# Two-layer attention block, 8 cores: which engine makes the first rests, what the first deviation reads, and which queue brings the parameters

## The edit

VectorE makes all eight rests of x in the prologue and the rests of the first k and q weights; GpSimd makes none of these, and begins the rests of the first two v weights when VectorE is through (`first_split`). The deviation is taken from the PSUM bank itself, and the mean is copied to SBUF later. The four parameter loads go from SyncE's queue to ScalarE's, behind a wait for the first chunk of x. The scalings of `bias` and `obias` stand behind the first half's HI parts and the rest of the q weights.

```diff
@@ -155,6 +155,8 @@
         stage_ready = [sem(f"stage_ready{i}") for i in range(2)]
         stage_used = [sem(f"stage_used{i}") for i in range(2)]
         w_hi = sem("w_hi")
+        w_first_hi = sem("w_first_hi")
+        first_split = sem("first_split")
         w_ready = {n: sem(f"w_ready_{n}") for n in "qkvo"}
         acc_ready = [sem(f"acc_ready{c}") for c in range(KC)]
         acc_done = sem("acc_done")
@@ -248,10 +250,6 @@
                     sp.dma_start(acc[:, c, halves[half]], x[c * P:(c + 1) * P, halves[half]]).then_inc(acc_ready[c], 16)
             for n, (kind, pair) in enumerate(FIRST_W):
                 sp.dma_start(first_w(n).rearrange("p k m -> p (k m)"), w[pair, :, KINDS.index(kind), :]).then_inc(w_first[n], 16)
-            sp.dma_start(bias[:], b.rearrange("t p j -> p t j")).then_inc(params, 16)
-            sp.dma_start(gnw[:], gn[0]).then_inc(params, 16)
-            sp.dma_start(gnb[:], gn[1]).then_inc(params, 16)
-            sp.dma_start(obias[:], pb.rearrange("l p c -> p l c")).then_inc(params, 16)
             for n in range(2):
                 load_stage(sp, n)
 
@@ -507,19 +505,24 @@
 
                 nc.scalar.activation(raw[:, c, halves[half]], acc[:, c, halves[half]], ACT.Identity, bias=coef_b[:, c:c + 1], scale=coef_a[:, c:c + 1]).then_inc(x_ready[late(c)], 1)
 
-            def round_w(kind, pair, source):
-
-                nc.scalar.activation(w_tile(kind, pair, HI), source, ACT.Copy).then_inc(w_hi, 1)
+            def round_w(kind, pair, source, signal):
+
+                nc.scalar.activation(w_tile(kind, pair, HI), source, ACT.Copy).then_inc(signal, 1)
 
             def next_stage(n):
 
                 act.wait_ge(stage_used[n % 2], 1).then_inc(stage_used[n % 2], -1)
                 load_stage(act, n + 2)
 
+            act.wait_ge(acc_ready[0], 32)
+            act.dma_start(gnw[:], gn[0]).then_inc(params, 16)
+            act.dma_start(gnb[:], gn[1]).then_inc(params, 16)
+            act.dma_start(bias[:], b.rearrange("t p j -> p t j")).then_inc(params, 16)
+            act.dma_start(obias[:], pb.rearrange("l p c -> p l c")).then_inc(params, 16)
             for n, (kind, pair) in enumerate(FIRST_W):
 
                 act.wait_ge(w_first[n], 16)
-                round_w(kind, pair, first_w(n))
+                round_w(kind, pair, first_w(n), w_first_hi if n < 2 else w_hi)
 
             act.wait_ge(coef_ready, 1)
             for half in range(2):
@@ -544,7 +547,7 @@
                         if at == step:
 
                             act.wait_ge(stage_ready[n % 2], 16).then_inc(stage_ready[n % 2], -16)
-                            round_w(kind, pair, stage[n % 2][:])
+                            round_w(kind, pair, stage[n % 2][:], w_hi)
                     before = steps[layer][step]
                 for key in before + END_A:
                     take(layer, key)
@@ -629,15 +632,16 @@
 
                 dve.wait_ge(dve_own, 1).then_inc(dve_own, -1)
 
-            def group_mean():
+            def deviation():
 
                 dve.wait_ge(to_dve, 1).then_inc(to_dve, -1)
+                nc.vector.tensor_tensor(cvar[:], moments[:, :, 0], ps_m[bank[0, ("norm", "mean")]][:, 0:2 * KC].rearrange("p (c s) -> p c s", s=2)[:, :, 0],
+                                        ALU.subtract).then_inc(dve_own, 1)
+
+            def keep_group_mean():
+
                 n = bank[0, ("norm", "mean")]
-                own(nc.vector.tensor_copy(gmean[:], ps_m[n][:, 0:2 * KC].rearrange("p (c s) -> p c s", s=2)[:, :, 0]))
-                dve.sem_inc(small_free[n], 1)
-
-            def deviation():
-                nc.vector.tensor_tensor(cvar[:], moments[:, :, 0], gmean[:], ALU.subtract).then_inc(dve_own, 1)
+                nc.vector.tensor_copy(gmean[:], ps_m[n][:, 0:2 * KC].rearrange("p (c s) -> p c s", s=2)[:, :, 0]).then_inc(small_free[n], 1)
 
             def deviation_squared():
                 last_step()
@@ -663,7 +667,8 @@
                 last_step()
                 nc.vector.tensor_tensor(coef_b[:], gmean[:], coef_a[:], ALU.mult).then_inc(dve_own, 1)
                 last_step()
-                nc.vector.tensor_tensor(coef_b[:], gnb[:], coef_b[:], ALU.subtract).then_inc(coef_ready, 1)
+                own(nc.vector.tensor_tensor(coef_b[:], gnb[:], coef_b[:], ALU.subtract))
+                dve.sem_inc(coef_ready, 1)
 
             def split_first(half, c):
 
@@ -678,7 +683,14 @@
             def rest_x(layer, half, c, source):
 
                 dve.wait_ge(x_hi, hi_count(layer, half, c))
-                nc.vector.tensor_tensor(xs[:, LO, c, halves[half]], source[:, c, halves[half]], xs[:, HI, c, halves[half]].bitcast(F32), ALU.subtract).then_inc(x_split[half][1], 1)
+                part = 1 if layer else late(c)
+                nc.vector.tensor_tensor(xs[:, LO, c, halves[half]], source[:, c, halves[half]], xs[:, HI, c, halves[half]].bitcast(F32), ALU.subtract).then_inc(x_split[half][part], 1)
+
+            def rest_first_w(n):
+
+                kind, pair = FIRST_W[n]
+                dve.wait_ge(w_first_hi, n + 1)
+                nc.vector.tensor_tensor(w_tile(kind, pair, LO), first_w(n), w_tile(kind, pair, HI).bitcast(F32), ALU.subtract).then_inc(w_ready[kind], 1)
 
             nc.vector.memset(oscale[:, 0:1], 2.0 ** -0.5)
             own(nc.vector.memset(oscale[:, 1:2], 1.0))
@@ -690,23 +702,27 @@
                 channel_stats(2 * c)
                 channel_stats(2 * c + 1)
             channel_moments()
-            group_mean()
             deviation()
             deviation_squared()
             channel_variance()
+            keep_group_mean()
+            rest_first_w(0)
             group_variance()
 
             dve.wait_ge(params, 64)
             coefficients()
-            own(nc.vector.tensor_scalar(bias[:, :, 0], bias[:, :, 0], SCALE, None, ALU.mult))
-            own(nc.vector.tensor_scalar(obias[:, 0, :], obias[:, 0, :], oscale[:, 0:1], None, ALU.mult))
             for half in range(2):
                 for c in range(KC):
                     split_first(half, c)
-                for c in range(KC // 2, KC):
-
-                    dve.wait_ge(x_ready[1], 1).then_inc(x_ready[1], -1)
+                if half == 0:
+                    rest_first_w(1)
+                    own(nc.vector.tensor_scalar(bias[:, :, 0], bias[:, :, 0], SCALE, None, ALU.mult))
+                    own(nc.vector.tensor_scalar(obias[:, 0, :], obias[:, 0, :], oscale[:, 0:1], None, ALU.mult))
+                for c in range(KC):
+
+                    dve.wait_ge(x_ready[late(c)], 1).then_inc(x_ready[late(c)], -1)
                     rest_x(0, half, c, raw)
+            dve.sem_inc(first_split, 1)
             for layer in range(LAYERS):
                 before = []
                 for step in range(STEPS):
@@ -787,13 +803,7 @@
                                     pattern=[[per_group, P // per_group], [0, per_group]], channel_multiplier=-1).then_inc(const_ready, 1)
             own(nc.gpsimd.memset(power[:], -0.5))
             inverse_root()
-            for n, (kind, pair) in enumerate(FIRST_W[:2]):
-                rest_w(kind, pair, first_w(n))
-            for half in range(2):
-                for c in range(KC // 2):
-
-                    pool.wait_ge(x_ready[0], 1).then_inc(x_ready[0], -1)
-                    rest_x(0, half, c, raw)
+            pool.wait_ge(first_split, 1)
             for n, (kind, pair) in enumerate(FIRST_W[2:]):
                 rest_w(kind, pair, first_w(2 + n))
             for layer in range(LAYERS):
```

## The program it belongs to

```python
# layer 0, per image: group norm, 8-head self-attention over 1024 pixels, projection, residual
xn = ((xg - mean) * rsqrt(var + 1e-6)).reshape(b, c, t) * gn_w + gn_b     # 32 groups of 16 channels
qkv = einsum('oc,bct->bot', qkv_w, xn) + qkv_b
weight = softmax(einsum('bct,bcs->bts', q * scale, k * scale))
a = einsum('bts,bcs->bct', weight, v)
x = (x2 + einsum('oc,bct->bot', proj_w, a) + proj_b) / sqrt(2)
# layer 1: the same attention without a norm; output projection and residual
out = softmax(q @ k.T * d_k ** -0.5) @ v @ w_proj + b_proj + x
```

## The kernel as it stood

| what | value |
|---|---|
| time, median of 3 runs | 491.01 us (491.0 to 492.02) |
| the profiled execution's own time | 489.56 us |
| its span, slowest core (all cores 484.5 to 487.8) | 487.8 us |
| TensorE matmuls busy | 447.2 us, 92% of the span |
| VectorE busy | 372.5 us, 76% |
| ScalarE busy | 252.5 us, 52% |
| GpSimd busy | 221.1 us, 45% |
| first k projection's first matmul starts | 22.60 us |
| first scores matmul starts | 35.72 us |

### Its profile

One profiled execution on the slowest core, in us unless ns is written; L12 is line 12 of the kernel. 1 busy time (PEld: TensorE's weight loads), 2 busy tenths in 40 slices (PEclk: granted clock), 3 DMA queues, 4 the chain that ended last, 5 costly groups with the idle time before them and its releaser, 6 DMA issues. The chain is left out here.

```text
span 487.8 us, 8504 instructions; the slowest of 8 cores (484.5 to 487.8 us)
## 1 busy us (share of the span) xinstructions
PE 447.2 (92%) x2756; PEld 293.3 (60%) x2756; DVE 372.5 (76%) x496; ACT 252.5 (52%) x437; POOL 221.1 (45%) x211
## 2 busy tenths in 40 slices
PE   0289999999999999987999999999999999988995
PEld 0157766666566656644876766666666666644584
DVE  3684776888888868899565577688888887888842
ACT  1434565555555655645543556555554654444464
POOL 1452545555544654654342445554554553345421
PEclk9999999999999999999999999999999999999898
DMA  8500487997887899888600169799798795777753
GB/s 196 107 1 1 91 187 178 214 199 173 196 208 174 180 191 191 199 204 212 148 1 1 14 134 208 173 210 214 143 222 203 159 206 134 171 176 165 177 151 127
DMA packets 32171, 76.08 MB, mean 156 GB/s; under 512 B 10112, under 2 KB 11136, under 8 KB 32128
## 3 DMA queue, kind: packets, MB, share of 16 engines
q1 hardware_dynamic: 28384, 68.73, 59.3%
q10 hardware_dynamic: 3744, 6.82, 9.2%
HBM read 10.51 MB, written 2.10 MB: 26 GB/s over the span
## 5 line engine op out<-in xcount | busy, mean ns | idle before, releaser
L756 POOL TENSOR_SCALAR probs<-probs,row_inv 128x1024 f32<-128x1024 f32 x120 | 134.8, 1123 | 203.4 <-POOLq L755 102.1
L572 DVE TENSOR_REDUCE neg_max<-ps_scores 128x1 f32<-128x1024 f32 x128 | 154.9, 1212 | 76.7 <-DVEq L571 76.1
L455 ACT ACTIVATE probs<-ps_scores,neg_max 128x1024 f32<-128x1024 f32 x120 | 134.2, 1119 | 135.4 <-ACTq L451 134.6
L588 DVE STREAM_TRANSPOSE probs_blocks<-probs 128x1024 f32<-128x1024 f32 x120 | 146.9, 1224 | 0.0
L345 PE MATMUL ps_scores<-k_heads,q_heads 64*128 64x512 f32 x512 | 129.5, 625 | 10.0 <-ACT probs L455 7.4
L376 PE MATMUL ps_small<-probs_t,v_pixels 128*64 128x256 f32 x1024 | 117.2, 382 | 2.0 <-issue 1.1
L376 PEld LDWEIGHTS ps_small<-probs_t,v_pixels 128*64 128x64 f32 x1024 | 73.1, 137 | 36.8 <-issue 2.7
L345 PEld LDWEIGHTS ps_scores<-k_heads,q_heads 64*128 64x128 f32 x512 | 44.4, 187 | 60.0 <-issue 44.2
L391 PEld LDWEIGHTS ps_small<-o_hi,w_o 128*128 128x128 f32 x256 | 44.1, 191 | 36.4 <-issue 36.1
L391 PE MATMUL ps_small<-o_hi,w_o 128*128 128x256 f32 x256 | 61.6, 305 | 1.1 <-PEq L285 1.1
L313 PE MATMUL ps_small<-xs,w_k 128*128 128x512 f32 x192 | 49.7, 409 | 7.0 <-DVE xs L670 6.1
(11 more groups left out here) (64 smaller groups left out, 240.4 us busy)
## 6 DMA issues: line engine op xcount, KB each, us to landing
probs_t<-probs_blocks SPq DMA_DIRECT2D x480, 128.0 KB, 3.4
w_stage<-w ACTq DMA_DIRECT2D x26, 256.0 KB, 5.1
acc<-x SPq DMA_DIRECT2D x8, 256.0 KB, 5.9
probs_t<-w SPq DMA_DIRECT2D x4, 256.0 KB, 9.0
y<-acc SPq DMA_DIRECT2D x4, 256.0 KB, 2.7
y<-acc SPq DMA_DIRECT2D x8, 128.0 KB, 1.9
w_stage<-w SPq DMA_DIRECT2D x2, 256.0 KB, 5.8
bias<-b SPq DMA_DIRECT2D x1, 12.0 KB, 8.0
```

What stands on the lines that cost most here:

```text
L455: nc.scalar.activation(probs_of(layer, u), ps_s[n % SLOTS][:], ACT.Exp, bias=neg_max[:, u % 2:u % 2 + 1], accum_out=row_sum[:, u % 2:u % 2 ...
L572: nc.vector.tensor_reduce(neg_max[:, u % 2:u % 2 + 1], ps_s[(2 * layer * STEPS + u) % SLOTS][:], AX_X, ALU.max, negate=True).then_inc(max_ ...
L588: done = nc.vector.transpose(blocks[g % 3][:, :, :, u % 2, u // 2 % 2, :].rearrange("p t c i -> p c t i"), probs_of(layer, u).rearrange("p ...
L756: nc.gpsimd.tensor_scalar(probs_of(layer, u), probs_of(layer, u), row_inv[:, u % 8:u % 8 + 1], 1.0, ALU.mult, ALU.mult).then_inc(probs_rea ...
```

## Measured

Faster: a run takes 0.68% less time than it did.

The changed kernel takes 487.11 us (median of 7 runs, 485.57 to 488.71) against 490.83 us before (7 runs). The ratio is 0.9932, with a 95% interval of 0.9905 to 0.9959: 0.4 to 1.0% faster. The prediction, 488.3 us, lies 1.2 us above. All times and ratios in this document are of fast runs: in some executions of any of these kernels the cores of a die ran at a lower granted clock and took 7 to 16% longer, and those are left out.

The account below looks back on a forecast made before the run. The first k, q and second k projections were taken to bound the kernel; ending them 3.7 us earlier, less 1.0 us for parameter traffic holding up x, gave 2.7 us less: 488.3 us, range 487.0 to 490.3 us.

Parts of the forecast that it names:

- The prologue's chain bounds, and what it saves reaches the end: First k, q and second k projections, ending at 34.86 us, gate the scores; prologue savings should reach the end almost whole.
- The two coefficient operations fall from 1.14 and 1.16 us to 0.16 us: Two 128x4 operations ahead of the first HI part: both take 0.16 us with GpSimd idle, so 2.0 us go.
- HI parts take 0.5 us alone, rests 0.64, half 0 takes 5.7 us: VectorE's prologue work without GpSimd beside it: half 0 ends at 24.9 us, half 1 takes another 4.6, to 29.5.
- TensorE ends the second k 12.0 us behind the first HI part: End of the projections ahead of the scores: 31.0 to 31.2 us, set by TensorE, not the rests; 3.7 us earlier.
- The first HI part starts 2.9 us sooner: Start moves from 22.00 to near 19.1 us: deviation 0.40, coefficients 2.0, scalings about 0.6 us off; one wait adds 0.1.
- The parameters' packets hold up x by 1.0 us: Tiny parameter packets share DMA engines with x's last chunk, which the statistics await: 1.0 us lost; strongest slower case 5 us.
- The scalings: The two scalings of the biases move behind the first HI part, taking about 0.6 us off ahead of it.

## Afterwards

### Why the prediction was right

The kernel became 3.7 us faster (490.83 to 487.11 us, ratio 0.9932, interval 0.9905 to 0.9959), where 2.7 us had been forecast. The main cause is that GpSimd's work on SBUF no longer holds VectorE up in the prologue: in the kernel before it stretched two coefficient operations from 0.16 to 1.14 and 1.16 us, HI parts from 0.5 to 0.97 us, and the last two rests of x from 1.28 to 3.48 us. Two runs show it. With the rests alone put back on GpSimd, everything else of the change kept, the kernel took 491.77 us, as long as before. With VectorE making all rests, but GpSimd kept busy with six subtractions that nothing waits for (and, behind them, with its v weight rests beside VectorE's last rests), it took 495.24 us, longer than before. So it isn't just that VectorE makes a rest in about 0.65 us and GpSimd in 1.26; with GpSimd busy on SBUF, VectorE's shorter time gains nothing. How the gain divides between the rests of the weights k and q, those of x and those of v, which GpSimd now makes later, no run separates.

Step by step:

- *The prologue's chain bounds, and what it saves reaches the end.* Right. The first scores start 2.78 us earlier (medians of the cores, 35.28 to 32.50 us), and from there to the end it takes 450.81 us before and 450.78 us after.
- *The two coefficient operations fall from 1.14 and 1.16 us to 0.16 us.* Right: 0.16 us each. In the run with GpSimd kept busy they were back at 1.14 and 1.00 us, each ending within 0.03 us of the GpSimd instruction beside it. The Trainium skill, GPSIMD Engine Reference, Key points, says that GpSimd shares its SBUF interfaces with VectorE and that instructions with two SBUF inputs, or in a 2-port mode, suffer from it. The traces agree for the coefficient operations, which have two inputs. The HI parts, with one tensor input, doubled too (0.54 to 1.03 us); whether they run in a 2-port mode no trace of this case shows.
- *HI parts take 0.5 us alone, rests 0.64, half 0 takes 5.7 us.* Right: 542 and 685 ns by the mean of the groups (overlaps left in), and on the slowest core half 0 runs from 20.19 to 25.85 us, 5.7 us.
- *TensorE ends the second k 12.0 us behind the first HI part.* It took 12.2 us (20.19 to 32.41 us), and all 12 matmuls ran without a gap: TensorE sets the end now.
- *The first HI part starts 2.9 us sooner.* This step missed: against the end of the statistics it starts 2.15 us sooner. The deviation, the coefficients and the scalings together gave 2.74 us of the 2.9, as the runs show in which no core waits for the loads, but here the wait for all four parameters, which had never been last, became so on five of eight cores. The loads sit on a queue of their own now and yet land later, obias at up to 18.9 us instead of 16.9 us, and the coefficients, which don't read it, waited for it. With the coefficients waiting only for the two that they read, the distance fell by another 0.6 us to 6.12 us, and with the loads back on SyncE's queue it was 6.13 us.
- *The parameters' packets hold up x by 1.0 us.* This missed too: the statistics end 0.2 us later (12.70 to 12.92 us), and putting the loads back didn't bring them forward (13.11 us). The 0.2 us lies within what separates single executions: they ended at 12.92 to 13.58 us in four kernels with the loads on ScalarE's queue and at 12.70 and 13.11 us in two with them on SyncE's, so a hold-up of some tenths stays possible. What the move of the loads did cost was 0.6 us, at another wait than the one named.
- *The scalings.* They were booked as 0.6 us off ahead of the HI parts and 0.5 us on behind them. That is nearly right: they only moved, 0.6 us off, and about 0.7 us on behind the HI parts (22.71 to 23.43 us on the slowest core). With the rests back on GpSimd, where VectorE still sets the end, they are a plain 0.8 us in its chain.

The forecast came out near the measurement although two steps missed: x was held up 0.8 us less than forecast, and the coefficients waited 0.6 us that the forecast didn't have, so that the two errors nearly cancel. That is luck. That the time moved by 3.7 us and the scores by 2.8 us is within the interval of the ratio (2.0 to 4.7 us).

### What to carry to other kernels

Before giving GpSimd a share of elementwise work, look at the VectorE rows beside it: if a 128x4 operation lasts as long as the GpSimd instruction, VectorE is being held up, and doing all of the work on VectorE can be faster than sharing it. A wait for a group of loads is as late as the slowest of them, so give what is needed first a semaphore of its own. An operation moved from one place of a serial chain to another of the same chain gains nothing.

### What the runs showed of the hardware

**Holding up goes both ways, and can last for the whole instruction.** A 128x4 operation of VectorE, 0.16 us alone, took 1.14 us beside GpSimd's 1.26 us and ended 0.02 us behind it. And in the changed kernel GpSimd's first v weight rest took 3.32 us beside four VectorE rests, where the next one, alone, took 1.27 us.

**A queue of their own made small loads later.** Issued on ScalarE's queue at 5.7 and 6.3 us, while x and the weights moved on SyncE's, bias and obias took 12.1 and 12.6 us to land; issued later, behind the weights on SyncE's own queue, 7.0 and 4.3 us (core 7 of either kernel). With nothing but this undone, the last of the loads landed at 16.7 to 17.5 us over the eight cores, against 16.7 to 18.9 us. The Trainium skill, DMA: Bandwidth & Descriptors, Queues, rings and completion order, says that each DMA engine goes round-robin between the queues that have work, a packet at a time. That loads of both queues progress together agrees with it (gnw landed at 11.4 us, ahead of SyncE's weights); why bias and obias then came so late was not tried.

**The clock fell behind a starved stretch.** TensorE in windows (length, busy us and matmuls, granted clock, DMA share, GB/s), of the kernel before on core 3, then of the changed kernel on the same core:

```profile
32.00:34.00 2.00, 1.51 (x6) 1.00 0.00 0
34.00:36.00 2.00, 0.48 (x3) 1.00 0.00 0
36.00:38.00 2.00, 2.00 (x6) 0.65 0.00 0
38.00:40.00 2.00, 2.00 (x6) 0.50 0.00 0
```

```profile
32.00:34.00 2.00, 1.14 (x6) 1.00 0.00 0
34.00:36.00 2.00, 2.00 (x10) 1.00 0.00 0
36.00:38.00 2.00, 2.00 (x10) 1.00 0.00 0
38.00:40.00 2.00, 2.00 (x18) 1.00 0.03 8
```

This is the last matmul ahead of the scores in the kernel before, on the same core:

```profile
34.66 0.47 PE L313 MATMUL ps_small<-xs,w_k 128*128 128x512 f32 x1 [0.98 <-PEq L309]
```

Before, TensorE stood still on this core for 0.98 us until the last rest was made, ran one matmul (34.66 to 35.13 us) and stood still for 0.86 us more until ScalarE had made `k_heads`; in the changed kernel only this second wait is left. The granted clock then fell from 1.00 to 0.50, that is from 2.4 to 1.2 GHz, in the first scores: 6 matmuls in 2 us instead of 10. Two of eight cores showed this before and none after, but five with the rests back on GpSimd and five with GpSimd kept busy. All eight cores before had about the same pause ahead of the scores, and six of them kept 1.00, so what decides it isn't shown. On the cores whose clock fell the starved prologue costs a second time: there the first maximum (VectorE's row maximum of the first scores) starts 2.9 to 3.8 us behind the first scores instead of 2.13 us.
